# Two first loads change queues, nine unused products stand in front, and the second keys come ahead of the first query product

**Trace summary.** The page is one execution under the profiler, slowest core; times in us unless marked ns, Lnnn a source line. Parts: engine busy times, 40 slices in busy tenths (PEclk is TensorE's granted clock), DMA queues, the critical chain, the costliest instruction groups (busy, mean ns, idle before and its releaser), DMA issues.

```text
span 69.5 us, 1405 instructions; the slowest of 8 cores (68.1 to 69.5 us)
## 1 busy us (share of the span) xinstructions
PE 63.7 (92%) x434; PEld 58.2 (84%) x434; DVE 49.4 (71%) x184; ACT 40.2 (58%) x128; POOL 30.9 (44%) x51
## 2 busy tenths in 40 slices
PE   4949999999999996999999999999999999999920
PEld 4939997889879984999899999999989898988800
DVE  0043786499999849636719999989988894987450
ACT  0733025883997999997998873026030684486200
POOL 5134033538388229969892350559985000000000
PEclk9999999999999999999999999999999999999999
DMA  0777999999989720000000000000000000002534
GB/s 0 192 162 245 308 304 318 311 297 307 286 300 308 302 80 5 0 0 0 0 9 0 0 0 0 0 0 5 0 0 9 0 5 0 0 0 100 202 137 165
DMA packets 3991, 7.57 MB, mean 109 GB/s; under 512 B 400, under 2 KB 1680, under 8 KB 3984
## 3 DMA queue, kind: packets, MB, share of 16 engines
q1 hardware_dynamic: 3552, 6.70, 30.5%
q10 hardware_dynamic: 432, 0.79, 3.7%
HBM read 6.44 MB, written 1.05 MB: 108 GB/s over the span
## 4 chain that ended last, share of the span: by engine, by line
PE 78%; ACT 6%; DMA 5%; DVE 5%; issue 1%; DVEq 0%
PE bank L665 26%; PE bank L808 6%; PE bank L658 6%; PE bank L660 6%; PE bank L659 5%; DMA first<-in_all 5%; PE bank L764 4%; PE bank L865 3%; PE bank L848 3%; PE bank L859 3%; PE bank L672 3%; PE bank L836 3%; PE bank L795 3%; PE bank L801 3%; DVE X L1207 2%; PE bank L778 2%
## 5 line engine op out<-in xcount | busy, mean ns | idle before, releaser
L665 PE MATMUL bank<-xT,A 128*128 128x256 f32 x32 | 7.7, 383 | 0.0
L665 PEld LDWEIGHTS bank<-xT,A 128*128 128x128 f32 x32 | 5.8, 190 | 0.9 <-issue 0.3
L672 PE MATMUL bank<-zeros 128*128 128x128 f32 x22 | 5.2, 424 | 1.0 <-POOL zeros L282 1.0
L310 POOL TENSOR_TENSOR rstd<-wide_var,nhalf 128x4 f32<-128x4 f32 x4 | 4.2, 1056 | 4.0 <-DVE wide_var L1086 3.9
L542 ACT ACTIVATE prob<-bank,nmax 128x128 f32<-128x128 f32 x16 | 5.7, 375 | 0.1
L672 PEld LDWEIGHTS bank<-zeros 128*128 128x128 f32 x22 | 4.9, 331 | 1.0 <-POOL zeros L282 1.0
L325 POOL TENSOR_TENSOR prob<-prob,ri 128x512 f32<-128x512 f32 x4 | 4.2, 1042 | 3.2 <-DVE ri L1142 3.2
L377 POOL TENSOR_TENSOR X<-O,bias_row 128x512 f32<-128x512 f32 x4 | 5.0, 1286 | 0.7 <-ACT bias_row L419 0.7
L419 ACT ACTIVATE xT<-bank 128x512 f32<-128x512 f32 x6 | 3.6, 597 | 2.7 <-PE bank L836 2.7
L306 POOL TENSOR_TENSOR rstd<-wide_var,nhalf 128x2 f32<-128x2 f32 x4 | 2.9, 727 | 4.5 <-DVE wide_var L1070 4.5
L1207 DVE SCALAR_TENSOR_TENSOR X<-bank,ri,X 128x256 f32<-128x256 f32 x8 | 3.7, 484 | 1.7 <-PE bank L865 1.6
(11 more groups left out here) (149 smaller groups left out, 192.9 us busy)
## 6 DMA issues: line engine op xcount, KB each, us to landing
YV<-in_all SPq DMA_DIRECT2D x4, 256.0 KB, 9.5
X<-in_all SPq DMA_DIRECT2D x3, 256.0 KB, 9.1
value_w<-in_all SPq DMA_DIRECT2D x2, 384.0 KB, 10.8
out<-X SPq DMA_DIRECT2D x3, 256.0 KB, 2.2
row<-in_all SPq DMA_DIRECT2D x1, 640.0 KB, 13.8
WqT<-in_all ACTq DMA_DIRECT2D x2, 257.0 KB, 7.2
turned<-in_all SPq DMA_DIRECT2D x1, 512.0 KB, 14.5
Y1T<-in_all SPq DMA_DIRECT2D x1, 512.0 KB, 16.1
```

Source lines behind the costliest of these rows:

```text
L310: pool.tensor_tensor(rstd[g][:, PER:STATS], wide_var[g][:, PER:STATS], nhalf[:], ALU.pow).then_inc(yv_rooted, 1)
L665: last = pe.matmul(dst, lhsT, rhs, start=(k == 0), stop=(k == len(terms) - 1))
L672: pe.matmul(unused, zeros[:], zeros[:], start=True, stop=True)
```

**Old kernel.**

| | before |
|---|---|
| time, median of 3 (lowest to highest), us | 72.98 (72.47 to 73.0) |
| span of the profiled execution, slowest core (core 1), us | 69.5 |
| spans of cores 0 to 7, us | 68.1, 69.5, 68.5, 69.4, 68.6, 68.5, 69.1, 68.5 |
| start of the first keys on TensorE, cores 0 to 7, us | 3.90, 4.82, 3.92, 4.84, 4.18, 4.62, 3.90, 4.70 |
| start of the second keys, cores 0 to 7, us | 7.95, 9.65, 8.38, 9.57, 8.47, 8.52, 9.12, 8.28 |
| start of the first queries, cores 0 to 7, us | 12.53, 13.88, 12.69, 13.80, 12.75, 12.78, 13.43, 12.69 |
| TensorE busy on core 1 | 63.7 us, 92% |
| VectorE, ScalarE, GpSimd busy | 71%, 58%, 44% |
| share of the 16 DMA engines busy, 7 to 15 us, core 1 | 97% and more |

**Computes.**

```python
# layer 0, for the contexts audio and video (text is x)
x1n = _ln(x1, ln1_g, ln1_b)
x2n = _ln(x2, ln2_g, ln2_b)
q = x1n @ Wq + bq
k = x2n @ Wk + bk
v = x2n @ Wv + bv
attn = softmax(einsum('bqe,bke->bqk', q, k) * scale)
ctx = einsum('bqk,bke->bqe', attn, v)
cma = ctx @ Wo + bo
...
output = out_a + out_v + text
residual = output
output = _ln(output, ln_g, ln_b) @ fc_W + fc_b
x = output + residual
# layer 1: the same attention of x on ctx_512 without norms, then x + out
```

**Patch.** SyncE's second load is WqT of context 0 instead of x of group 1, which goes to ScalarE's queue in its place. The unused products go from 6 and 5 to 9 and 6. TensorE makes the second keys and turns x of group 0 before the first query product; ScalarE copies in that order. VectorE normalizes x of group 0 before it scales group 1.

```diff
         def _(sp):
             sp.dma_start(first[:], wk[0]).then_inc(Wk_loaded[0], 16)
-            sp.dma_start(X[1][:].rearrange("p b d -> p (b d)"), x[1]).then_inc(x_loaded[1], 16)
+            sp.dma_start(WqT[0][:].rearrange("p e d -> p (e d)"), wqT[0]).then_inc(WqT_loaded[0], 16)
             sp.dma_start(second[:], wk[1]).then_inc(Wk_loaded[1], 16)
...
             act.dma_start(X[0][:].rearrange("p b d -> p (b d)"), x[0]).then_inc(x_loaded[0], 16)
-            act.dma_start(WqT[0][:].rearrange("p e d -> p (e d)"), wqT[0]).then_inc(WqT_loaded[0], 16)
+            act.dma_start(X[1][:].rearrange("p b d -> p (b d)"), x[1]).then_inc(x_loaded[1], 16)
             act.dma_start(WqT[1][:].rearrange("p e d -> p (e d)"), wqT[1]).then_inc(WqT_loaded[1], 16)
             warm_exp()
             make_C(1)
             copy_keys(0)
-            copy_A(0)
             copy_keys(1)
             copy_xT(0)
+            copy_A(0)
             copy_A(1)
             copy_xT(1)
             scale_A(0)
...
-            warm_clock(6, bank[7][:, 0:128])
+            warm_clock(9, bank[7][:, 0:128])
             keys(0)
             turn_b1()
-            warm_clock(5, bank[7][:, 0:128])
-            multiply_A(0)
+            warm_clock(6, bank[7][:, 0:128])
             keys(1)
             turn_x(0)
+            multiply_A(0)
             turn_A(0)
             multiply_A(1)
             turn_x(1)
...
             measure_x(0)
             scale_x(0)
             measure_x(1)
+            norm_x(0)
             scale_x(1)
-            norm_x(0)
             norm_x(1)
```

**Outcome.** The kernel now needs 0.83% more time.

| | before | after |
|---|---|---|
| time, median of 12 executions each (lowest to highest), us | 72.9 (72.47 to 73.16) | 73.38 (73.02 to 73.7) |
| after / before | | 1.0083 (95% interval 1.0049 to 1.0117) |
| profiled execution's own time, us | not listed | 73.03 |
| spans of cores 0 to 7, us | 68.1 to 69.5 | 70.2, 71.0, 70.5, 70.9, 70.0, 70.3, 69.7, 69.9 |
| second keys start, cores 0 to 7, us | 7.95 to 9.65 | 8.17, 8.57, 8.16, 8.73, 8.19, 8.59, 8.29, 8.58 |

The change made the kernel slower by 0.8%, about half a microsecond.

What follows compares the result with a forecast made beforehand. The last core sets the time and TensorE is nearly gapless from its first queries, so their start moves the end one for one. Queries at 14.1 to 14.8 against 13.88 us add 0.2 to 0.9: 73.7 us, range 72.8 to 74.5.

Steps and rivals of the forecast that it cites:

- The terms that it named: From second keys to queries: the moved WqT and KT product about 0.9 us, its uncovered copy and turn extra; 4.3 becomes about 5.7.
- what the longer front block gives: Six more unused passes before the second keys fill idle time, may raise the clock sooner: estimated 1 us back, core 1 alone.
- the swap of two equal loads: In the load queues: the two loads trade equal sizes and places, so this should move nothing.
- Its rival: Swapped loads land second weights before 8 us, clock rises early everywhere: queries at 13.4, time 72.5 us; no separate chance given.
- the start it was set against: First queries at 13.88 us on core 1 before; new starts of 14.1 to 14.8 counted as +0.2 to +0.9 us.

**Why the prediction was right, and where it was off.**

**The main cause: the order.** The change puts the first product of query weights and keys (WqT and KT) behind the second keys, and so behind the load of the second key weights. With only the order changed the kernel was slower by 0.67% (0.32 to 1.02%); the changed kernel with only the order put back was faster than the one before by 0.75% (0.46 to 1.05%). Before, that product filled the time in which TensorE would have waited for the second weights, and its copy by ScalarE ran under the second keys and the transposes of x, so that the turn of AT did not wait. Core 2 before:

```profile
6.98 1.14 PE L665 MATMUL bank<-WqT,KT 128*128 128x257 f32 x4 [0.44 <-DMA WqT<-in_all]
8.38 0.68 PE L665 MATMUL bank<-C,second 128*128 128x128 f32 x4 [0.26 <-DMA second<-in_all]
8.90 0.60 PE L764 MATMUL bank<-ident,xn 128*128 128x128 f32 x4
9.34 0.38 PE L705 MATMUL bank<-ident,AT 128*128 128x128 f32 x2
```

After, TensorE waits for the load with nothing to do (0.15 to 1.59 us on seven cores of the first profile, 0.36 to 1.97 us on all eight of a later one of the same kernel), then makes the product, and then waits 0.57 us for the copy. From second keys to queries it took 4.2 to 4.6 us on the cores before and 5.5 to 5.9 after. From the queries to the end every core at full clock takes 55.6 to 56.2 us, in all the profiles, and on core 1 before TensorE is busy for 45.46 of the 46 us from 14 to 60; so a later start of the queries is a later end.

**What the prediction had right.** It said that 4.3 us from second keys to queries would become about 5.7: measured 5.55 on core 2. The terms that it named, 0.9 us for the product and 0.75 from there to the turn, add up to 5.95, not 5.7. Measured were 1.60 us from the product's start to the turn, and 0.3 us of them came back, as the second product stood 0.53 us behind the start of the turn before (9.87 less 9.34) and 0.24 after (10.96 less 10.72). It said that the queries would start between 14.1 and 14.8 us: the eight cores started at 13.65 to 14.37 in the first profile, half of them below 14.1, and at 13.95 to 15.37 in the later one, where the second weights came as late as 9.8 us. It said that what the longer front block gives would be waited away behind the second weights, and put none of it into its sum; in the new order no gain of it is seen. It said that the swap of two equal loads moves nothing: 1.001 (0.9972 to 1.0049) with the swap alone. It forecast 73.7 us in a range of 72.8 to 74.5; 73.38 was measured. Its rival had two halves. The second weights landed before 8 us on core 0 alone (7.7 us; it was 7.5 before) and at 8.0 to 8.6 us on the others, and the second keys started at 8.16 us at the earliest. The early fast passes did come, with twelve in 1.50 to 1.74 us on every core, and did not help behind that wait.

**The step that was mis-sized: the start it was set against.** The prediction counted the new query starts, 14.1 to 14.8 us, from 13.88 us, as "+0.2 to +0.9 us", and so forecast 0.7 us more time than its median before; 0.5 was measured. The 13.88 was the slowest core of a single execution, one of about 71.4 us where 72.9 is the median. In the spans listed for the executions that were compared, the slowest core before has a median of 70.2 us on one chip and 70.1 on another, not 69.5, so its queries started near 14.4 (70.2 less 55.8, an estimate). The changed kernel's slowest core has a median of 70.6 on the second of these chips, so the metric moved by 0.5 us. The median over all cores moved by more, from 69.2 to 70.1. The late cores lose less: on core 7 of two profiles with the old counts, both with 2.34 us for ten passes and no wait for the second weights, the queries started at 14.04 us in the old order and at 14.70 in the new. So most of the chance, 0.55, stood on slower by over 1%, and the result was 0.83%, just within 1%.

**The gain that went missing.** The prediction put what the longer front block gives at 1 us, on core 1 alone. In the kernel before, cores whose first key weights landed late (4.4 us on core 1, 3.5 on core 0) idled up to 0.9 us; on two of them (cores 1 and 3) the passes behind stayed at 0.22 us each in place of 0.13 and these two were the last to end. (Core 7 idled 0.80 us and had fast passes all the same; core 6, without an idle time, took 1.86 us for ten: the idle time alone does not decide it.) With 9 and 6 unused products and nothing else changed, the kernel took 71.38 us against 72.08, a gain of 0.91% (0.57 to 1.25%), more than one core of eight in one profile suggested: such cores are in other executions others, four of eight in one profile, and the metric takes the slowest. That the faster passes are the gain fits the traces, 8 of 24 cores with 2.0 us or more for ten passes with the old counts and none of 40 over 1.74 us for twelve with the new. In the new order the same products gave nothing to be seen: 1.0067 with the old counts, 1.009 with the new (and the swapped loads, on another chip), and in the traces a core that is ready early waits for the second weights. With those weights ahead in the queue all cores started their second keys at 7.08 to 8.23 us, without a wait, and the ratio was 1.0033 (0.9986 to 1.008); that early cores wait there is shown in the timeline, but that this wait swallowed the whole gain is not, as its worth in time is not settled. So the parts do not add up: order and counts alone would make 0.9975 (1.0067 times 0.9909), and 1.0083 was measured.

**The stretch at a lower clock.** The first profile after shows a granted clock of 0.81 on the four cores of one die, where the part behind the queries took 0.6 to 1.1 us longer. On another chip the same kernel had a granted clock of 1.00 throughout its slowest core and the ratio was 1.009 (1.0048 to 1.0131), against 1.0083. It is not the cause of the slowdown. Whether the kernel before has it on that first chip was not seen. Its time there would fit: 72.9 us against 72.0 and 72.1 elsewhere, so a slowest core of some 71.0 us against 70.1 and 70.2 (an estimate, 72.9 less 1.9), and the changed kernel's slowest core had 71.5 there against 70.6. The Trainium skill, TensorE: Matmul & The Clock Gate, section "Seeing it yourself", tells of a peak-current limit that takes a whole die to 13/16 (0.81) of its clock; the level and the four cores of one die agree with this trace. It also says that the limit holds while the load lasts; here the clock of these cores was back at 1.00 from 28 us on, with TensorE of core 2 busy for all of the next 12 us, the other die, busy with the same work, does not show it, and the later profile on another chip does not show it at all.

**What to carry to other kernels.**

Before a real product is moved behind a load, look at what it does where it stands: here it filled a wait and gave its copy time to run, and the move made the stretch behind the load 0.9 to 1.6 us longer on each core. When the metric is the slowest of several cores, read the starts of all cores and of several executions, since a change that cures the late core, another one each time, is worth more, and one that delays all of them less, than the typical core tells. Time a change of several parts part by part: here one part cost 0.7% and hid another that alone gives 0.9%.

**What the runs showed of the hardware.**

- The granted clock in the profile's rows reads 1.00 in the first microseconds, also where unused passes take 0.234 us each (4.21 us for 18) and later ones 0.125 us (1.50 us for 12). That the early ones ran at the lower of the two levels (1.2 against 2.4 GHz) is read from the durations alone.
- When passes become fast differs by core in the same execution: in the changed kernel's first profile the first 18 passes took 3.63 us on core 2 and 4.21 on core 1, and the next 12 took 1.50 and 1.74; in the later profile of the same kernel the first 18 took 3.87 us on core 2. The Trainium skill, TensorE: Matmul & The Clock Gate, section "What's actually happening", says that the array starts throttled, that activity releases it, and that the number of slow products varies from run to run of one kernel; the trace agrees.
- The clock can fall behind a wait for a load, and need not. With the order alone changed, core 3 of the profiled execution waited 1.87 us for the second weights; its windows then show:

```profile
9.33:12.70 3.37, 3.37 (x12) 2.54 (x12) 2.15 (x12) 1.23 (x3) 0.95 (x2) 0.55 0.99 323
12.80:14.00 1.20, 0.65 (x4) 0.66 (x5) 0.00 (x0) 0.39 (x1) 1.04 (x3) 0.88 1.02 320
14.00:60.00 46.00, 45.33 (x338) 42.12 (x338) 37.30 (x137) 31.64 (x103) 26.03 (x35) 1.00 0.24 73
```

  The mean of that stretch is 0.55, and from 10.0 to 12.5 us the rows read 0.50, the lower of the two levels (1.2 GHz). The product of WqT and KT took 1.92 us in place of 1.03, and this core's queries started at 16.34 us, the latest of any. Core 1 of the same execution waited 2.45 us and kept its clock. The comparison of times does not rest on that execution. A core with a mean clock of 0.970 or 0.976 stands in 3 of 10 executions with the order alone, 1 of 10 of the changed kernel on the later chip and 2 of 10 with the second weights ahead, and in none of the 81 executions in the old order on these chips (51 of the kernel before, 30 of others); only the one was traced, so what stood before the others is not shown.
